# Edge fields copied to PSUM, and one reduction for two sums, in the last layer of a graph network

## The diff under test

A new view FLD of PSUM bank 7 holds the eight fields of the four tiles of a supertile, two copies in turn. VectorE copies them there from V at the start of each supertile, and OH, DOT and the message part at L825 read the field from FLD, no longer from V. DSUM becomes one reduction over the three components of DOT; before, it was two additions.

```diff
-        DSUM = sb("DSUM", [P, 2, ST_TILES, MUL])
+        DSUM = sb("DSUM", [P, ST_TILES, MUL])
+        FLD = PS[:, 7, 0:2 * FIELDS * ST_TILES].rearrange("p (c f v) -> p c f v", c=2, v=ST_TILES)
...
-                        sh1 = V[:, SH + 1:SH + 4, t].rearrange("p m v -> p v m").unsqueeze(3).to_broadcast(four)
+                        sh1 = FLD[:, s % 2, SH + 1:SH + 4, :].rearrange("p m v -> p v m").unsqueeze(3).to_broadcast(four)
+                        v.wait_ge(prod_done, k + 2)
+                        nc.vector.tensor_copy(FLD[:, s % 2, :, :], V[:, :, t]).then_inc(fld_done, 1)
                         v.wait_ge(msg_done[2], k + 1)
-                        v.wait_ge(prod_done, k + 2)
+                        v.wait_ge(fld_done, k + 1)
                         nc.vector.tensor_tensor(OH[:, s % 2, :, :],
                                                 IOTA[:, :].unsqueeze(1).to_broadcast([P, ST_TILES, WINDOW]),
-                                                V[:, DST, t].unsqueeze(2).to_broadcast([P, ST_TILES, WINDOW]),
+                                                FLD[:, s % 2, DST, :].unsqueeze(2).to_broadcast([P, ST_TILES, WINDOW]),
                                                 ALU.is_equal)
...
-                        v.wait_ge(d_step, k * 4 + 1)
-                        nc.vector.tensor_tensor(DSUM[:, 0, :, :], DOT[:, :, 0, :], DOT[:, :, 1, :], ALU.add
-                                                ).then_inc(d_step, 1)
+                        v.wait_ge(d_step, k * 3 + 1)
+                        nc.vector.reduce_sum(DSUM[:, :, :], DOT[:, :, :, :].rearrange("p v m u -> p v u m"), AX.X
+                                             ).then_inc(d_step, 1)
                         nc.vector.tensor_tensor(msg[:, :, 0, 0, :], w[:, :, 0, :], gs[:, :, 0, :], ALU.mult)
-                        v.wait_ge(d_step, k * 4 + 3)
-                        nc.vector.tensor_tensor(DSUM[:, 1, :, :], DSUM[:, 0, :, :], DOT[:, :, 2, :], ALU.add
-                                                ).then_inc(d_step, 1)
                         nc.vector.tensor_tensor(msg[:, :, 1, 1:4, :], w[:, :, 2, :].unsqueeze(2).to_broadcast(four),
                                                 gs[:, :, 1:4, :], ALU.mult)
+                        v.wait_ge(d_step, k * 3 + 2)
                         nc.vector.tensor_tensor(msg[:, :, 0, 1:4, :], WBG[:, :, :].unsqueeze(2).to_broadcast(four),
                                                 sh1, ALU.mult)
-                        v.wait_ge(d_step, k * 4 + 4)
-                        nc.vector.tensor_tensor(msg[:, :, 1, 0, :], w[:, :, 3, :], DSUM[:, 1, :, :], ALU.mult
+                        v.wait_ge(d_step, k * 3 + 3)
+                        nc.vector.tensor_tensor(msg[:, :, 1, 0, :], w[:, :, 3, :], DSUM[:, :, :], ALU.mult
                                                 ).then_inc(prod_done, 1)
```

More of the change, by code:

```diff
@@ L250, in build @@
         gs_done = sem("scaled_rows_ready")
+        fld_done = sem("edge_fields_copied")
         prod_done = sem("products_done")
```

## What the kernel has to compute

```python
w = relu(edge_length_embedded @ W_fc1 / sqrt(10)) @ W_fc2 / sqrt(100)
wA, wB, wC, wD = split(w, 32)                      # per edge, 32 channels each
y0, y1 = _lin_irreps(x0, x1, W_l1_0e, W_l1_1o)     # table of nodes, 32 + 3*32
g0, g1 = y0[edge_src], y1[edge_src]                # gather
sh0, sh1 = edge_attr[:, 0], edge_attr[:, 1:4]      # fields of the edge
outA = wA * g0 * sh0
outB = wB * g0 * sh1
outC = wC * g1 * sh0
outD = wD * einsum('eum,em->eu', g1, sh1) / sqrt(3)
mid = segment_sum([outA, outD, outB, outC], edge_dst)
```

## The kernel as it stood

| | before |
|---|---|
| median of 3 runs | 3162.86 us (3156.97 to 3164.33) |
| span of the profiled execution | 3163.6 us |
| GpSimd busy | 2304.4 us (73%) |
| TensorE matmul busy | 2284.4 us (72%) |
| VectorE busy | 1352.2 us (43%) |
| ScalarE busy | 663.2 us (21%) |
| chain that ended last, by engine | GpSimd 38%, issue 27%, DMA 20%, TensorE 9%, ScalarE 2%, VectorE 1% |

### Its profile

The page is one execution under the profiler, slowest core; times in us unless marked ns, Lnnn a source line. Parts: engine busy times, 40 slices in busy tenths (PEclk is TensorE's granted clock), DMA queues, the critical chain, the costliest instruction groups (busy, mean ns, idle before and its releaser), DMA issues.

```text
span 3163.6 us, 41719 instructions
## 1 busy us (share of the span) xinstructions
PE 2284.4 (72%) x9076; PEld 1577.9 (50%) x9076; DVE 1352.2 (43%) x4491; ACT 663.2 (21%) x1921; POOL 2304.4 (73%) x2373
## 2 busy tenths in 40 slices
PE   6666666666666666666667767669888888888887
PEld 3343443344444334433444545446666666666665
DVE  4422222222222222222234444346666666666665
ACT  5000000011111100000011111124444444444443
POOL 0677777777777577777777777767777777777775
PEclk9655555566666655555555555568898989999998
DMA  6421222222222222221122222212212222222223
GB/s 227 140 53 52 52 53 53 59 79 79 76 78 77 74 52 52 53 52 52 52 56 60 59 59 59 59 41 54 54 53 54 54 53 53 53 53 54 54 53 80
DMA packets 112781, 203.88 MB, mean 64 GB/s; under 512 B 42218, under 2 KB 57913, under 8 KB 112683
## 3 DMA queue, kind: packets, MB, share of 16 engines
q0 software_dynamic: 76176, 157.97, 19.2%
q1 hardware_dynamic: 36586, 45.71, 4.4%
HBM read 170.30 MB, written 37.31 MB: 66 GB/s over the span
## 4 chain that ended last, share of the span: by engine, by line
POOL 38%; issue 27%; DMA 20%; PE 9%; ACT 2%; DVE 1%; POOLq 1%; ACTq 1%; DVEq 0%; SPq 0%
POOL GT L499 38%; DMA GT<-table_rel,STAGE 19%; PE PS L1111 6%; ACT STAGE L940 2%; PE PS L1050 1%; PE PS L1068 1%; DMA GT<-table_y,STAGE 1%; DMA X<-in_x 1%; PE PS L1181 1%; ACTq L940 0%; DVE BN L529 0%; DMA table_rel<-TB 0%; POOLq L493 0%; PE PS L1082 0%; ACT RW L875 0%
## 5 line engine op out<-in xcount | busy, mean ns | idle before, releaser
L499 POOL DMA_INDIRECT GT<-table_rel,STAGE x1568 | 1484.0, 946 | 503.8 <-issue 407.8
L1111 PE MATMUL PS<-OH,GT 128*128 128x128 f32 x3136 | 1139.7, 471 | 678.1 <-DMA GT<-table_rel,STAGE 580.3
L1111 PEld LDWEIGHTS PS<-OH,GT 128*128 128x128 f32 x3136 | 746.1, 298 | 1072.6 <-DMA GT<-table_rel,STAGE 882.2
L499 POOL DMA_INDIRECT GT<-table_y,STAGE x784 | 801.9, 1023 | 249.5 <-issue 236.5
L729 DVE TENSOR_TENSOR ACC<-ACC,PS 128x128 f32 (+1 forms) x591 | 193.5, 327 | 1119.2 <-PE PS L1111 1117.5
L1181 PE MATMUL PS<-OH,TB 128*128 128x128 f32 x3136 | 467.3, 311 | 133.1 <-DVE TB L828 132.7
L1181 PEld LDWEIGHTS PS<-OH,TB 128*128 128x128 f32 x3136 | 432.6, 221 | 159.8 <-DVE TB L828 159.7
L771 DVE TENSOR_SCALAR OH<-IOTA,V 128x128 f32<-128x128 f32 x1568 | 443.0, 365 | 94.1 <-issue 92.1
L940 ACT ACTIVATE STAGE<-V 128x4 int32 (+1 forms) x597 | 119.7, 202 | 1667.3 <-PE PS L1111 1595.2
L1007 ACT ACTIVATE GS<-GT,V 128x128 f32<-128x128 f32 x784 | 301.5, 398 | 400.1 <-DMA GT<-table_y,STAGE 397.3
L1152 PEld LDWEIGHTS PS<-FC,HR 100*128 100x128 f32 x1576 | 196.3, 196 | 161.6 <-issue 160.0
(11 more groups left out here) (101 smaller groups left out, 904.9 us busy)
## 6 DMA issues: line engine op xcount, KB each, us to landing
GT<-table_rel,STAGE POOLq DMA_INDIRECT x1568, 2.5
table_rel<-TB SPq DMA_DIRECT2D x13, 1024.0 KB, 4.3
table_rel<-TB SPq DMA_DIRECT2D x25, 512.0 KB, 3.2
GT<-table_y,STAGE POOLq DMA_INDIRECT x784, 2.5
basis_t<-in_basis SPq DMA_DIRECT2D x1, 4000.0 KB
EA<-basis_t SPq DMA_DIRECT2D x200, 20.0 KB
table_y<-TB SPq DMA_DIRECT2D x25, 128.0 KB, 1.9
out_x<-X SPq DMA_DIRECT2D x1, 2944.0 KB
```

The costliest lines, as they stand in the source:

```text
L499: pool.indirect_dma_start(out=GT[:, s * ST_TILES + j, :], out_offset=None, in_=table, in_offset=IDX(ap=STAGE[:, s, j:j + 1], axis=0)).then ...
L1111: last = nc.tensor.matmul(PS[:, B_OUT + s % 2, 0:WINDOW], GT[:, s * ST_TILES + j, :], OH[:, s % 2, j, :], start=j == 0, stop=j == ST_TILES ...
```

## Expected

GpSimd's issue of gathers was taken to bound the last layer. From 3163 us, 62 us of gather stretch came off and 3 us for TensorE came back: 3104 us, between 3094 and 3145.

## Timing with the edit

The kernel now needs 1.8% less time.

| | before | after |
|---|---|---|
| median of 4 runs | 3161.62 us (3156.97 to 3164.33) | 3101.11 us (3100.24 to 3101.29) |
| ratio to before | | 0.9815, 95% interval 0.9803 to 0.9827 |
| span of the profiled execution | 3163.6 us | 3098.4 us |
| 784 gathers from table_y, busy, mean | 801.9 us, 1023 ns | 739.8 us, 944 ns |
| VectorE busy | 1352.2 us | 1402.9 us |

The account below looks back on a forecast made before the run.

Parts of the forecast that it names:

- What bounds the layer: Last layer: GpSimd, issuing 784 gathers from table_y one after another, sets the pace; VectorE waits 344.8 us there.
- Which gathers are long: Last layer: one gather in four, starting during a VectorE operation on two SBUF operands, takes 1.24 to 1.35 us.
- The size, 784 x (1023 - 944 ns) = 62 us: Last layer: gathers fall from a mean of 1023 ns to 944 ns, saving about 62 us.
- What VectorE gets on top fits in its idle time: Each supertile: copy 0.15 us, a wait and 0.15 us more for the reduction fit in 1.4 to 2 us idle.
- TensorE, a close second, takes back 3 us: Last layer: 4.3 us of matmul per supertile against a period of about 5.0 us; 3 us added back.
- That every operation with two SBUF operands had to be freed: Last layer: every two-operand VectorE operation gets a PSUM operand, so the gathers' stretch of about 62 us goes.
- the same rule: A gather starting while VectorE works on two SBUF operands is held, ending about 0.81 us after that operation ends.

## Review

### Why the prediction was right, and where it missed

The cause of the 60.5 us: in the last layer GpSimd issues 784 gathers one after another and sets the pace. In the kernel before, 205 of them were held by 0.30 us on average, because they began while VectorE was at work on two SBUF operands; they ended 0.82 us after that operation's end. With one operand in PSUM none was held, and the gathers' busy time fell from 801.9 to 739.8 us. With the same instructions, but the copied fields in SBUF, the kernel took 3168.89 us and 242 gathers were held. That run shows that the place of the operand is the cause.

- What bounds the layer: the forecast said GpSimd's issue of gathers, with VectorE idle. Right. Over the kernel before, the changed one and five variants the span less the gathers' busy time stays between 2358.5 and 2361.9 us.
- Which gathers are long: the forecast read from two long gathers and a plain one that a gather is held by an operation with two SBUF operands and ends 0.81 us after it. Right for the last layer: the 860 held gathers of six kernels end so, 0.81 to 0.84 us after it. Its size of a held gather, 1.24 to 1.35 us, fits 142 of the 205; the others spread from 0.98 to 1.39 us. Its support from the layers ahead, whose comparisons have one tensor operand and whose gathers keep a mean of 946 ns, hides an exception: there 19 of 1568 gathers lasted 0.99 to 1.06 us and ended 0.81 to 0.82 us after the end of such a comparison. So two SBUF operands are not the only case in which a gather is held. The Trainium skill, "SBUF — State Buffer", section "Who interferes with whom", says that a VectorE instruction with two SBUF inputs contends with a GpSimd instruction that reads SBUF, and that a tensor_reduce never contends on this chip; the trace agrees on both (205 gathers held before, and those under the reduction last 0.94 us). The same section tells of a probe in which such a two-input operation did not stall a DMA whose descriptors GpSimd makes; for these gathers, whose indices lie in SBUF, the measurement decides: they were held, up to 1388 ns.
- The size, 784 x (1023 - 944 ns) = 62 us: measured 62.1 us in the gathers' busy time, and 61.9 us from the first gather's start to the last. Right.
- What VectorE gets on top fits in its idle time: right. The copy takes 187 ns, OH starts 0.29 us after the copy's start, and the reduction takes up 0.50 us of VectorE's time where the two sums took up 0.40 us. VectorE's idle time ahead of DOT fell from 361.7 us, 1.85 us in each supertile, to 226.8 us, 1.16 us in each, and GpSimd idled as long between its gathers as before, 249.4 us. The sizes were off: the forecast had 0.15 us for the copy and 0.15 us more for the reduction, which took 0.19 us and 0.10 us more.
- TensorE, a close second, takes back 3 us: this step missed. It is a close second, with 4.5 us of matmul in a period of 5.0 us per supertile (the forecast had 4.3 us), and the message matmuls' wait for VectorE fell from 133.1 to 99.0 us. Yet from first gather to last the layer gave back at most 0.3 us of the 62 us. TensorE's mean granted clock over the layer was 0.93, before 0.91. That the medians differ by 60.5 us, near the 59 us forecast, is no sign of the term: the span of the profiled executions differs by 65.2 us, of which 3.3 us lie ahead of the layer.
- That every operation with two SBUF operands had to be freed: the forecast put no share on the two halves. With the fields in PSUM and the two sums kept the kernel took 3105.82 us; with the one reduction and the fields still read from SBUF it took 3146.95 us, 13.5 us less than the 3160.44 us of the kernel before beside it. The 13.5 us are mostly not freed gathers: 196 were still held, for 0.26 us each and not 0.30 us.
- Expectations made after the result with the same rule missed where they took the times of meeting from another kernel. With only OH reading SBUF, 60 to 100 us were expected and 10 us measured, because OH then started with the gather or just behind it, and held 45 gathers. With OH begun 0.4 us earlier, mostly ahead of the gather, 124 gathers were held, and the kernel took 3130.48 us.

### What to carry to other kernels

When GpSimd's gathers set the pace, look at the longest of them in the timeline, and at what VectorE does as they start. If it is an operation with two SBUF operands, giving it one from PSUM takes the hold away, even at the price of a copy, as long as VectorE has idle time. A small broadcast operand is enough, and the one-operand reduction held none without it. That an operation has only one tensor operand is not enough by itself: a few gathers were held under such comparisons (below). How much an edit to such an operation costs or gains depends on which of the two engines starts first, by hundredths of a microsecond, so count the long gathers of the new trace rather than reckon from the old one.

### What the runs showed of the hardware that was not expected

- Who is held depends on the order. An addition with two SBUF operands that started 0.05 us ahead of a gather made it last 1.04 us; one that started 0.02 us ahead did not, and took 0.34 us itself in place of 0.28 us. The Trainium skill, "SBUF — State Buffer", section "SBUF: two separate sides", says that of a VectorE operation with two SBUF inputs and a GpSimd operation that reads SBUF, the one that starts first gets the shared port pair for its whole instruction and the other fully blocks. The traces agree where VectorE is first: the gather waits for the operation's end. Where VectorE begins with the gather or behind it they do not: within 0.03 us of the gather's start the additions lost 0.02 to 0.07 us on average, while the gather lasted 0.94 us, and those begun 0.06 to 0.1 us behind its start took their usual 280 ns.
- The hold is not set by the operation's size but by what is left of it: 0.28 us additions, 0.55 us products and 0.68 us comparisons all leave the gather the same rest, 0.82 us on average.
- With OH reading its field from SBUF, and all waits the same, it started 0.40 us after the copy's start at the median and not 0.29 us; with the copied fields in SBUF, 0.48 us.
- An operation with one tensor operand can hold a gather too. In the first two layers of the kernel before, 19 gathers ended 0.81 to 0.82 us after the end of the comparison at L771, which takes a tensor and per-edge numbers, all in SBUF; the longest took 1057 ns. The kernel after has 13 of them. Here the comparison ends at 126.60, the gather at 127.42:

```profile
126.26 0.34 DVE L771 TENSOR_SCALAR OH<-IOTA,V 128x128 f32<-128x128 f32 x1
...
126.39 1.03 POOL L499 DMA_INDIRECT GT<-table_rel,STAGE  x1 [0.30 <-issue]
```

In all they cost little: the 1568 gathers of those layers keep a mean of 946 ns.
